# Where the block products stand in the output projection of a fused attention kernel

## The chip, the cores and the metric

The kernel runs on one core of a Trainium2 chip. The metric is the device time of one execution in microseconds (us). TensorE multiplies matrices, VectorE, ScalarE and GpSimd do elementwise work, and SyncE issues transfers (DMAs). The profile calls them PE (PEld for its weight loads), DVE, ACT, POOL and SP.

## The reference

Two sequences of 1024 tokens with 256 features go through an attention block and a linear layer, each with a residual and a layer norm. What matters here, shortened:

```python
q = rmsnorm(rope((h @ Wq_c @ Wq_up).reshape(b, t, 16, 128)))     # 16 heads
k_sw, v_sw = rmsnorm(rope(h @ Wk)), h @ Wv                       # one key and value head
ck = rmsnorm(h.reshape(b, t // 16, 16 * 256) @ W_comp)           # one key per block of 16 tokens
c_out = attend(q @ ck * scale, blocks before the token, sink, ck)      # ck is key and value
sw_out = attend(50 * tanh(q @ k_sw * scale / 50), last 64 tokens, sink, v_sw)
ao = c_out + sw_out
attn = (ao by 4 groups @ Wg).reshape(b, t, 1024) @ Wo
x1 = layernorm(x + attn)
out = layernorm(x1 + x1 @ ternary(weight).T + bias)
```

## The kernel before, in words

Wg and Wo are multiplied once into one matrix for each head, `Weff`, kept as a high and a low 16-bit part. For the block attention, the block values `ck` are multiplied by `Weff` ahead of the loop into `CW`, one row for each pair of block and head. So block attention adds to the projection as a product of the block probabilities with `CW`, and window attention as a product of its output `ao` with `Weff`.

The loop goes over 16 tiles of 128 tokens, eight of each sequence. It is a software pipeline written by hand: `all_steps` calls `step(i, front, mid, proj, ffn)` for i from -1 to 17 on every engine, and each engine works through its own instructions in program order. In step i, `front` prepares the queries of tile i + 1, `mid` does the attention of tile i, `proj` the projection of tile t = i - 1 and its first layer norm, and `ffn` the linear layer of tile i - 2. Semaphores join the engines.

TensorE in one middle step, in order:

1. the queries of tile i + 1 (L467);
2. the transposes of x1 of tile i - 2 (L549);
3. window scores (L576) in four products, with the linear layer of tile i - 2 (L556) after the second; they need the queries' transposes (`s_qt`) and the score banks that VectorE frees (`d_ao`);
4. block scores (L586, L590);
5. `project_high` (L629): 32 matmuls of the high part of `ao` of tile t with both parts of `Weff`;
6. `values(0)` (L658): eight products of window probabilities with values, two matrix instructions each. The first three need the mask of GpSimd (`g_mask`), those of pairs 0 and 6 on wait for ScalarE's block exponentials (`a_ec`), since they write into banks from which these read;
7. `project_low` (L637): 16 matmuls of the low part of `ao`;
8. `project_blocks` (L609): groups(t) = t % 8 + 1 products of a chunk of block probabilities `PcT` (128 rows, the last one 112) with the rows of `CW`, in 32-bit floats, two matrix instructions each;
9. `values(1)` (L658): the second value group;
10. `probs_T` (L676): transposes of the block probabilities of tile i, after VectorE's `query_rest`.

All projection products of a tile add up in the lower half of bank 7 of the accumulators. The signal `p_o` says that the sum is done; VectorE then computes y (L1118). In the last projection step (i = 16), which has no attention beside it, `project_blocks` already comes first.

VectorE in a middle step: sums of squares of the queries (L1010), second layer norm (L1018, L1020), rotation (L1028, L1029, L1051), the maxima of the block scores (L1039), scaling of the queries (L1060), `divide(0)` after the first value group (L1076, L1080, L1082, L1090), `query_rest` twice (L1104), y and its statistics (L1118 to L1128), `divide(1)` after the second value group. The last product of a `divide` signals `d_ao`.

ScalarE: tanh and exponentials of the window scores (L803, L807), 16 exponentials of the block scores, one for each head (L816), the high part of the queries (L698), the high part of `ao` (L698), the copy `PcT` of the transposed block probabilities (L698, signal `a_ct`), squares of the queries (L767).

GpSimd: the inverse roots for the query norm (L1207), the masks (L1201), the division of the block probabilities (L1215), the low part of `ao` (L1191, `output_low`) twice, and around them the first layer norm's end (L1222, L1226, L1230) and the second's (L1235). SyncE issues the transposing transfers of the queries (L359) and of `ao` (L369, signals `s_ah` and `s_al`), and the output.

Of the kernel before, what the change touches and what calls it, by code (L numbers as in the profile page):

```python
# [8 lines left out]
HEADS, D, QC = 16, 128, 64  # L9
# [4 lines left out]
P = 128  # L14
NT = BATCH * SEQ // P
SPREAD = 2.0 ** 3.5
TPB = SEQ // P
# [29 lines left out]
def build(nc, h, wqc, wqup, wk, wv, wcomp, qnw, knw, sink, wg, wo, fw, fb, rope_t, block_t, window_t, out):  # L47
# [8 lines left out]
    with ctx:  # L56
        def sb(name, shape, dt=f32):
            return ctx.enter_context(nc.sbuf_tensor(name, shape, dt))
# [6 lines left out]
        def sem(name):  # L65
            return ctx.enter_context(nc.semaphore(name))
# [17 lines left out]
        Weff = sb("Weff", [P, 2, HEADS, HID], f16)  # L84
        staged = sb("staged", [P, HEADS, HID])
        CW = sb("CW", [P, CHUNKS, HID])
# [15 lines left out]
        aoT = sb("aoT", [P, 2, 2, PAIRS, P], f16)  # L102
# [16 lines left out]
        def part(room, start, pattern, size=HEADS * D, **axes):  # L119
            return room[:, start:start + size].rearrange(pattern, **axes)  # L120
# [30 lines left out]
        PcT = part(room_wo, 1024, "p (a q) -> p a q", TPB * P, q=P)  # L151
# [13 lines left out]
        def bank(b, n=1):  # L165
            return PS[:, 512 * b:512 * (b + n)]
# [19 lines left out]
        s_cwa, s_cwd, s_cww, s_cwr = sem("s_cwa"), sem("s_cwd"), sem("s_cww"), sem("s_cwr")  # L186
# [5 lines left out]
        p_q, p_sw, p_cs, p_o, p_pv, p_ct, p_xt, p_f = (sem(n) for n in (  # L192
            "p_q", "p_sw", "p_cs", "p_o", "p_pv", "p_ct", "p_xt", "p_f"))
# [3 lines left out]
        a_sq, a_tanh, a_es, a_ec, a_qt, a_ct, a_at, a_xt = (sem(n) for n in (  # L197
            "a_sq", "a_tanh", "a_es", "a_ec", "a_qt", "a_ct", "a_at", "a_xt"))
# [14 lines left out]
        def ffn_bank(mid):  # L213

            return bank(7) if mid else bank(6)

        def wait(eng, s, value):

            if value > 0:
                eng.wait_ge(s, value)  # L220

        def groups(t):

            return t % TPB + 1
# [74 lines left out]
        def copied(eng, g):  # L299

            if g < 0:
                return
            if g in G_H:
                eng.wait_ge(s_hl, G_H.index(g) + 1)
                return
            if g in G_KV:
                n = G_KV.index(g)
                eng.wait_ge(s_kvd if n % 2 else s_kva, n // 2 + 1)
                return
            for first, n, at in ((G_XC, 4, 0), (G_KT, 5, 4)):  # L310
                if first <= g < first + n:
                    eng.wait_ge(s_lo, at + g - first + 1)
                    return
            if G_WE <= g < G_CW:
                eng.wait_ge(s_wl, g - G_WE + 1)
                return
            if G_CW <= g < G_FT:
                eng.wait_ge(s_cwa if by_scalar[g] else s_cwd,
                            sum(by_scalar[x] == by_scalar[g] for x in range(G_CW, g + 1)))
                return  # L320
            before = [x for x in range(G_CK, g + 1) if not (G_WE <= x < G_FT or G_XC <= x < G_XC + 4 or G_KT <= x < G_KT + 5)]
            eng.wait_ge(s_eva if by_scalar[g] else s_evd, sum(by_scalar[x] == by_scalar[g] for x in before))
# [69 lines left out]
        def _(pe):  # L392
# [49 lines left out]
            for m in range(BLK):  # L442
                for k in range(KC):
                    last = nc.tensor.matmul(b[:, 0:D], hB[:, k, m, :], wcomp_s[:, KC * m + k, :],
                                            start=m == k == 0, stop=m == BLK - 1 and k == KC - 1)
# [3 lines left out]
            for g in range(4):  # L449
                b = begin(G_XC + g)  # L450
                at = (g % 2) * 512
                for k in range(KC):
                    for n, (hp, wp) in enumerate(PARTS):
                        last = nc.tensor.matmul(b, wqc2[:, wp, k, :, :].rearrange("p r n -> p (r n)"),
                                                hT[hp][:, k, g // 2, at:at + 512],
                                                start=k == n == 0, stop=k == KC - 1 and n == 2)
# [21 lines left out]
            for g in range(4):  # L478
                b = begin(G_KT + g)
                for t in range(4):  # L480
                    last = nc.tensor.transpose(b[:, t * P:(t + 1) * P], K[:, 4 * g + t, :], ident[:, :])
# [6 lines left out]
            for g in range(8):  # L488
                b = begin(G_WG + g)
                for k in range(KC):  # L490
                    for f in range(2):
                        last = nc.tensor.transpose(b[:, (2 * k + f) * P:(2 * k + f + 1) * P],
                                                   wg_s[:, 2 * g + f, k * P:(k + 1) * P], ident[:, :])
# [44 lines left out]
            def step(i, front, mid, proj, ffn):  # L538
                if front:
                    t = i + 1  # L540
                    if t:
                        queries(t)
                if ffn:
# [4 lines left out]
                    for k in range(KC):  # L548
                        last = nc.tensor.transpose(ffn_bank(mid)[:, HID + k * P:HID + (k + 1) * P],  # L549
                                                   x1[:, k * P:(k + 1) * P], ident[:, :])  # L550
# [17 lines left out]
                if mid:  # L568
# [3 lines left out]
                    for u, b in enumerate((6, 4, 5, 6)):  # L572
                        wait(pe, *((a_tanh, 4 * i + 1) if u == 3 else (d_ao, 2 * i)))
                        c, hf = divmod(u, 2)
                        for n, (kp, qp) in enumerate(PARTS):
                            last = nc.tensor.matmul(bank(b), kT[:, kp, at + c * WIN:at + c * WIN + P],  # L576
                                                    qT[:, qp, 8 * hf:8 * hf + 8, c * WIN:(c + 1) * WIN],
                                                    start=n == 0, stop=n == 2)
# [5 lines left out]
                    for hf in range(2):  # L584
                        pe.wait_ge(a_tanh, 4 * i + 2 + hf)
                        nc.tensor.matmul(bank(4 + hf)[:, 0:8 * n], level[:, :], below[:, 8 * hf:8 * hf + 8, NBLK - n:],  # L586
                                         start=True, stop=True)
                        for hd in range(8):
                            for kp, qp in PARTS:
                                last = nc.tensor.matmul(bank(4 + hf)[:, hd * n:hd * n + n - 1],  # L590
                                                        qT[:, qp, 8 * hf + hd, :], ckTs[:, kp, first:first + n - 1],
                                                        start=False, stop=True, skip_group_check=True)
# [4 lines left out]
                    output_weights()  # L597
                o = bank(7)[:, 0:HID]

                def project_blocks(start, chunks):  # L600

                    if 0 in chunks:
                        pe.wait_ge(a_ct, t + 1)
                        if t == 0:
                            pe.wait_ge(s_cwr, 16)
                    end, last = groups(t) - 1, None
                    for g in chunks:
                        rows = P - HEADS if g == end else P
                        last = nc.tensor.matmul(o, PcT[0:rows, g, :], CW[0:rows, TPB * (t // TPB) + g, :],  # L609
                                                start=start and g == 0, stop=not start and g == end)  # L610
                    return last

                if proj:

                    t = i - 1
                    if i == 1:
                        copied(pe, G_FT)
                    wait(pe, d_y, t)
                    if ffn and mid:
                        pe.wait_ge(d_fr, t)  # L620
                    if not mid:
                        project_blocks(True, range(groups(t)))
                    pe.wait_ge(s_ah, 32 * t + 32)

                def project_high():

                    for hd in range(HEADS):
                        for wp in range(2):
                            last = nc.tensor.matmul(o, aoT[:, 0, hd % 2, hd // 2, :], Weff[:, wp, hd, :],  # L629
                                                    start=mid and hd == wp == 0, stop=False)  # L630
                    return last

                def project_low():

                    pe.wait_ge(s_al, 32 * t + 32)
                    for hd in range(HEADS):
                        last = nc.tensor.matmul(o, aoT[:, 1, hd % 2, hd // 2, :], Weff[:, 0, hd, :],  # L637
                                                start=False, stop=not mid and hd == HEADS - 1)
                    return last

                if proj and mid:
                    project_high()
                elif proj:
                    project_high()
                    project_low().then_inc(p_o, 1)

                def values(c):

# [16 lines left out]
                    value_weights()  # L665
                if proj and mid:
                    project_low()
                    project_blocks(False, range(groups(t))).then_inc(p_o, 1)
                if mid:
                    values(1)  # L670

# [9 lines left out]
                if mid:  # L681
# [4 lines left out]
                    probs_T(1)  # L686

            all_steps(step)


# [571 lines left out]
```

## Time and profile before

| | |
|---|---|
| median of 3 runs | 435.04 us (433.79 to 436.04) |
| the profiled execution | 433.26 us |
| its span in the profile | 431.3 us |
| mean granted TensorE clock | 0.966 of full speed |
| TensorE matmuls, busy | 374.5 us, 87% |
| VectorE busy | 339.8 us, 79% |
| GpSimd busy | 302.6 us, 70% |
| ScalarE busy | 275.1 us, 64% |

The busy time of an engine counts its instructions, not its waits. Setup ahead of the loop takes the first 77 us or so; the attention steps run from there to about 405 us, each 18.6 to 22.2 us long, and the rest is the last projection and linear layer. Matmuls are pipelined, so the first rows of two groups can overlap by a tenth or two of a microsecond; differences between starts are the safer measure.

### The profile page before, as it was taken

How to read it: one execution, taken by the hardware profiler on the slowest of the kernel's cores; microseconds unless marked ns; L12 is line 12 of the kernel's file. 1: busy time of each engine (PE TensorE's matmuls, PEld its weight loads, DVE VectorE, ACT ScalarE, POOL GpSimd, SP SyncE). 2: the span in 40 equal slices, each digit the busy share in tenths (PEclk: the TensorE clock that was granted, in tenths of full speed). 3: DMA queues.
4: the chain of work that ended last, by engine and by line, in shares of the span. 5: the costliest groups of instructions: out<-in, count | busy, mean ns of one | idle time of the engine just before them, and what ended most of it. 6: DMA issues, size and time to landing. Idle time of an engine off the chain costs nothing.

```text
span 431.3 us, 8663 instructions
## 1 busy us (share of the span) xinstructions
PE 374.5 (87%) x3111; PEld 305.3 (71%) x3111; DVE 339.8 (79%) x679; ACT 275.1 (64%) x802; POOL 302.6 (70%) x190
## 2 busy tenths in 40 slices
PE   6996798688898999999898999898999999888782
PEld 5994586476676868687877786776777687767671
DVE  3686798859989999998898889999898998952411
ACT  3558845948584957667676757685958595846100
POOL 1836180538777897979797969797978888776705
PEclk9998999969999999999999999999999999999785
DMA  7992006688768597859584767685776858492330
GB/s 249 300 268 94 1 0 99 247 241 100 123 76 134 98 139 96 123 109 124 99 116 91 105 108 109 112 112 108 101 130 82 145 87 133 87 126 47 56 55 24
DMA packets 148235, 50.19 MB, mean 116 GB/s; under 512 B 136545, under 2 KB 146785, under 8 KB 147937
## 3 DMA queue, kind: packets, MB, share of 16 engines
q1 hardware_dynamic: 147376, 49.31, 64.4%
q8 instruction: 25, 0.41, 0.4%
q10 hardware_dynamic: 816, 0.33, 0.3%
q14 instruction: 18, 0.14, 0.1%
HBM read 11.87 MB, written 4.19 MB: 37 GB/s over the span
## 4 chain that ended last, share of the span: by engine, by line
PE 30%; DVE 20%; ACT 17%; POOL 14%; issue 11%; DMA 4%; SPq 1%; POOLq 0%; ACTq 0%; DVEq 0%
ACT room_h L816 12%; PE PS L658 8%; POOL ao L1191 6%; PE PS L609 4%; PE PS L576 4%; DVE room_wg L1090 3%; DVE ao L1090 3%; PE PS L637 3%; PE PS L427 3%; PE PS L629 3%; POOL room_wo L1235 3%; DMA aoT<-ao 2%; DVE room_K L1039 2%; DVE room_K L1104 2%; PE PS L467 2%
## 5 line engine op out<-in xcount | busy, mean ns | idle before, releaser
L1191 POOL TENSOR_TENSOR ao<-room_wg,ao 128x1024 f16<-128x1024 f32 x32 | 68.2, 2133 | 24.8 <-ACT ao L698 17.8
L658 PE MATMUL PS<-V,room_wg 128*128 128x129 f32 x512 | 69.9, 288 | 14.9 <-ACT room_h L816 8.9
L658 PEld LDWEIGHTS PS<-V,room_wg 128*128 128x128 f32 x512 | 64.7, 200 | 20.7 <-ACT room_h L816 11.3
L1201 POOL TENSOR_TENSOR room_wg<-room_comp,keep 128x1024 f32<-128x1024 f32 x32 | 74.7, 2356 | 2.0 <-ACT room_comp L807 2.0
L816 ACT ACTIVATE room_h<-PS,room_K 128x8 f32<-128x8 f32 (+7 forms) x256 | 70.4, 361 | 2.6 <-DVE room_K L1039 2.3
L816 ACT ACTIVATION_READ_ACCUMULATOR room_h<-PS,room_K 128x1 f32 x256 | 61.8, 247 | 0.0
L629 PE MATMUL PS<-Weff,aoT 128*128 128x256 f16 x512 | 58.5, 273 | 2.5 <-DMA aoT<-ao 2.4
L1207 POOL TENSOR_TENSOR ny<-nx,nu 128x16 f32<-128x16 f32 x16 | 46.8, 2923 | 18.4 <-DVE nx L1012 18.3
L629 PEld LDWEIGHTS PS<-Weff,aoT 128*128 128x128 f16 x512 | 48.9, 97 | 8.5 <-issue 2.6
L576 PE MATMUL PS<-room_h,kT 128*128 128x512 f16 x192 | 46.3, 379 | 6.9 <-DVE room_wg L1090 6.6
L803 ACT ACTIVATE room_comp<-PS 128x512 f32<-128x512 f32 x64 | 37.4, 599 | 16.1 <-PE PS L576 15.9
L698 ACT ACTIVATE room_wo<-PS 128x128 f32<-128x128 f32 (+7 forms) x16 | 10.4, 651 | 49.3 <-PE PS L676 49.3
L1090 DVE TENSOR_TENSOR room_wg<-PS,r 128x768 f32<-128x768 f32 x64 | 41.0, 682 | 0.6
L467 PE MATMUL PS<-wqup_p,xcT 128*128 128x512 f32 x128 | 36.5, 421 | 4.3 <-POOL wqup_p L1162 3.7
L1010 DVE TENSOR_REDUCE ssq<-room_wg 128x8 f32<-128x1024 f32 x30 | 35.6, 1216 | 3.5 <-ACT room_wg L767 2.8
L1104 DVE TENSOR_TENSOR room_K<-PS,room_K 128x1024 f16<-128x1024 f32 x32 | 37.8, 1219 | 0.5
L1215 POOL TENSOR_TENSOR room_h<-room_h,room_K 128x112 f32<-128x112 f32 (+7 forms) x16 | 22.0, 1373 | 22.6 <-DVE room_K L1080 22.6
L1060 DVE TENSOR_TENSOR PS<-PS,ny 128x1024 f32<-128x1024 f32 x32 | 37.6, 1222 | 0.0
L576 PEld LDWEIGHTS PS<-room_h,kT 128*128 128x128 f16 x192 | 17.7, 97 | 27.9 <-issue 7.2
L609 PE MATMUL PS<-CW,room_wo 128*128 128x256 f32 (+1 forms) x144 | 35.5, 394 | 0.0
L698 ACT ACTIVATE room_K<-PS 128x1024 f16<-128x1024 f32 x32 | 32.5, 1117 | 2.2 <-DVE PS L1060 2.2
L767 ACT ACTIVATE room_wg<-PS 128x1024 f32<-128x1024 f32 x30 | 30.5, 1023 | 4.8 <-PE PS L467 4.6
(178 smaller groups left out, 759.5 us busy)
## 6 DMA issues: line engine op xcount, KB each, us to landing
H<-in_L_attn_h SPq DMA_DIRECT2D x4, 512.0 KB, 6.3
room_wg<-in_L_attn_Wg SPq DMA_DIRECT2D x1, 2048.0 KB, 12.6
cw_rows<-staged SPq DMA_DIRECT2D x1, 2048.0 KB, 6.4
CW<-cw_rows SPq DMA_DIRECT2D x1, 2048.0 KB, 7.9
out<-room_wo SPq DMA_DIRECT2D x16, 128.0 KB, 2.6
CW<-in_L_attn_Wq_up SPq DMA_DIRECT2D x2, 512.0 KB, 12.5
room_wo<-in_L_attn_Wo SPq DMA_DIRECT2D x1, 1024.0 KB, 13.8
room_h<-room_K SPq DMA_TRANSPOSE x64, 3.2
```

The lines of the kernel that those rows point to most:

```text
L467: last = nc.tensor.matmul(qbank(hf)[:, (n % 2) * 512:(n % 2 + 1) * 512], xcT[:, t * P:(t + 1) * P], wqup_p[:, w, n * 512:(n + 1) * 512], s ...
L576: last = nc.tensor.matmul(bank(b), kT[:, kp, at + c * WIN:at + c * WIN + P], qT[:, qp, 8 * hf:8 * hf + 8, c * WIN:(c + 1) * WIN], start=n ...
L609: last = nc.tensor.matmul(o, PcT[0:rows, g, :], CW[0:rows, TPB * (t // TPB) + g, :], start=start and g == 0, stop=not start and g == end)
L629: last = nc.tensor.matmul(o, aoT[:, 0, hd % 2, hd // 2, :], Weff[:, wp, hd, :], start=mid and hd == wp == 0, stop=False)
L658: last = nc.tensor.matmul(pv, Pm[:, c, 2 * pr:2 * pr + 2, :], V[:, 2 * i + c, :], start=True, stop=True)
L698: nc.scalar.activation(dst, src, ACT.Copy).then_inc(s, 1)
L816: last = nc.scalar.activation(Ec[:, 0:n, hd], bank(4 + hd // 8)[:, (hd % 8) * n:(hd % 8 + 1) * n], ACT.Exp, bias=mn[:, hd:hd + 1], accum_o ...
L1090: last = V_.tensor_tensor(o, pv, r, ALU.mult)
L1104: V_.tensor_tensor(qp[:, 1, heads, :], by_head(hf), qp[:, 0, heads, :], ALU.subtract).then_inc(d_ql, 1)
L1191: G.tensor_tensor(ao16[:, 1, :, c, :], ao[:, c, :, :], ao16[:, 0, :, c, :], ALU.subtract).then_inc(g_al, 1)
L1201: G.tensor_tensor(Pm[:, c, :, :], E[:, c, :, :], keep[:, :, :], ALU.mult).then_inc(g_mask, 1)
L1207: G.tensor_tensor(ny[:, 0:HEADS], nx[:, 0:HEADS], nu[:, 0:HEADS], ALU.pow).then_inc(g_rs, 1)
```

## The change

`project_blocks` loses its arguments and is called for every projection step at one place, ahead of the wait for the transposed `ao` (`s_ah`) and of `project_high`. It starts the accumulation in bank 7. `project_low` now always ends it, and signals `p_o`. In a middle step the order thus changes from high, values(0), low, blocks, values(1) to blocks, high, values(0), low, values(1). The block products' waits, for `a_ct` and once for the transfer of `CW`, move with them.

```diff
-                def project_blocks(start, chunks):
-
-                    if 0 in chunks:
-                        pe.wait_ge(a_ct, t + 1)
-                        if t == 0:
-                            pe.wait_ge(s_cwr, 16)
-                    end, last = groups(t) - 1, None
-                    for g in chunks:
-                        rows = P - HEADS if g == end else P
-                        last = nc.tensor.matmul(o, PcT[0:rows, g, :], CW[0:rows, TPB * (t // TPB) + g, :],
-                                                start=start and g == 0, stop=not start and g == end)
-                    return last
+                def project_blocks():
+
+                    pe.wait_ge(a_ct, t + 1)
+                    if t == 0:
+                        pe.wait_ge(s_cwr, 16)
+                    for g in range(groups(t)):
+                        rows = P - HEADS if g == groups(t) - 1 else P
+                        nc.tensor.matmul(o, PcT[0:rows, g, :], CW[0:rows, TPB * (t // TPB) + g, :],
+                                         start=g == 0, stop=False)
...
-                    if not mid:
-                        project_blocks(True, range(groups(t)))
+                    project_blocks()
                     pe.wait_ge(s_ah, 32 * t + 32)
...
                     for hd in range(HEADS):
                         for wp in range(2):
-                            last = nc.tensor.matmul(o, aoT[:, 0, hd % 2, hd // 2, :], Weff[:, wp, hd, :],
-                                                    start=mid and hd == wp == 0, stop=False)
-                    return last
+                            nc.tensor.matmul(o, aoT[:, 0, hd % 2, hd // 2, :], Weff[:, wp, hd, :],
+                                                    start=False, stop=False)
...
                         last = nc.tensor.matmul(o, aoT[:, 1, hd % 2, hd // 2, :], Weff[:, 0, hd, :],
-                                                start=False, stop=not mid and hd == HEADS - 1)
-                    return last
-
-                if proj and mid:
+                                                start=False, stop=hd == HEADS - 1)
+                    last.then_inc(p_o, 1)
+
+                if proj:
                     project_high()
-                elif proj:
-                    project_high()
-                    project_low().then_inc(p_o, 1)
+                    if not mid:
+                        project_low()
...
                 if proj and mid:
                     project_low()
-                    project_blocks(False, range(groups(t))).then_inc(p_o, 1)
                 if mid:
                     values(1)
```

## Rows read from the trace of the kernel before

**Rows 1.** The page: busy time by engine, with its share of the span.

```profile
PE 374.5 (87%) x3111; PEld 305.3 (71%) x3111; DVE 339.8 (79%) x679; ACT 275.1 (64%) x802; POOL 302.6 (70%) x190
```

**Rows 2.** TensorE's waits over the span: total us, times, longest.

```profile
PE PS L658 <- ACT room_h L816: 8.9, 10, 1.4
```

**Rows 3.** TensorE's timeline, step n = 2, second half: start, us, what, [idle].

```profile
281.56 1.46 PE L576 MATMUL PS<-room_h,kT 128*128 128x512 f16 x6 [0.44 <-DVE room_wg L1090]
...
286.38 3.65 PE L629 MATMUL PS<-Weff,aoT 128*128 128x256 f16 x32
290.09 1.61 PE L658 MATMUL PS<-V,room_wg 128*128 128x129 f32 x12
291.95 0.71 PE L658 MATMUL PS<-V,room_wg 128*128 128x129 f32 x4 [0.25 <-ACT room_h L816]
292.50 1.91 PE L637 MATMUL PS<-Weff,aoT 128*128 128x256 f16 x16
294.24 1.03 PE L609 MATMUL PS<-CW,room_wo 128*128 128x256 f32 x4
295.11 1.95 PE L658 MATMUL PS<-V,room_wg 128*128 128x129 f32 x16
...
301.25 1.02 PE L576 MATMUL PS<-room_h,kT 128*128 128x512 f16 x4 [0.44 <-DVE room_wg L1090]
```

**Rows 4.** The chain of the same step: start us, us, what.

```profile
291.95 0.73 PE PS L658 x4
...
295.66 1.21 DVE room_K L1104
...
298.22 0.14 DVE dn L1076 x2
```

**Rows 5.** GpSimd's timeline, same step.

```profile
301.19 2.14 POOL L1191 TENSOR_TENSOR ao<-room_wg,ao 128x1024 f16<-128x1024 f32 x1
```

**Rows 6.** TensorE's timeline, n = 4, first half.

```profile
161.59 3.65 PE L629 MATMUL PS<-Weff,aoT 128*128 128x256 f16 x32
...
167.48 0.71 PE L658 MATMUL PS<-V,room_wg 128*128 128x129 f32 x4 [0.67 <-ACT room_h L816]
...
176.79 1.46 PE L576 MATMUL PS<-room_h,kT 128*128 128x512 f16 x6 [0.44 <-DVE room_wg L1090]
```

**Rows 7.** TensorE's timeline, n = 6 and n = 7, first half.

```profile
208.72 0.71 PE L658 MATMUL PS<-V,room_wg 128*128 128x129 f32 x4 [1.15 <-ACT room_h L816]
...
218.73 1.46 PE L576 MATMUL PS<-room_h,kT 128*128 128x512 f16 x6
...
224.01 3.66 PE L629 MATMUL PS<-Weff,aoT 128*128 128x256 f16 x32
...
230.37 0.71 PE L658 MATMUL PS<-V,room_wg 128*128 128x129 f32 x4 [1.35 <-ACT room_h L816]
...
240.94 1.46 PE L576 MATMUL PS<-room_h,kT 128*128 128x512 f16 x6
```

**Rows 8.** Timeline of TensorE and its weight loads, n = 8.

```profile
245.83 3.65 PE L629 MATMUL PS<-Weff,aoT 128*128 128x256 f16 x32
...
251.11 0.52 PEld L658 LDWEIGHTS PS<-V,room_wg 128*128 128x128 f32 x4 [0.21 <-ACT room_h L816]
...
261.98 1.46 PE L576 MATMUL PS<-room_h,kT 128*128 128x512 f16 x6 [0.89 <-DVE room_wg L1090]
```

**Rows 9.** Timeline of all engines around the last attention step; then the window's clock.

```profile
394.89 0.71 PE L658 MATMUL PS<-V,room_wg 128*128 128x129 f32 x4 [1.35 <-ACT room_h L816]
...
402.20 0.23 DVE L1076 TENSOR_TENSOR dn<-PS,e 128x6 f32<-128x6 f32 x2 [0.30 <-PE PS L658]
...
405.33 0.66 PE L549 MATMUL PS<-ident,room_wo 128*128 128x128 f32 x2 [2.30 <-DVE room_wg L1090]
...
405.30:408.30 3.00, 2.49 (x6) 1.80 (x7) 0.00 (x0) 0.38 (x1) 3.00 (x2) 0.50 0.99 145
```

**Rows 10.** The chain ahead of the step with n = 8.

```profile
238.55 1.03 ACT room_wo L698
```

**Rows 11.** SyncE's timeline ahead of the loop.

```profile
83.04 0.38 SPq L380 DMA_DIRECT2D CW<-cw_rows  x1
```

**Rows 12.** The page's DMA issues: size, median us to landing.

```profile
CW<-cw_rows SPq DMA_DIRECT2D x1, 2048.0 KB, 7.9
```

**Rows 13.** The block products' line: ns min/median/max, first and last start.

```profile
L609 PE MATMUL PS<-CW,room_wo x144: 377/379/635, 109.9 to 413.3; 128*128 128x256 f32 x112, 112*128 112x256 f32 x32
```

## What the change was expected to do, before it was run

> **What bounds the kernel now.** I read the page first: TensorE is the busiest engine, 87% of the span [rows 1]. That would make it the bound, so I asked the waits, the chain and the timeline of one loop step which engine ends each stretch.
>
> The loop body has the same order on TensorE in each middle step: scores, high outputs (L629), first value group (L658), low outputs (L637), block products (L609), second value group (L658), transposes, queries, next scores. I call the first matmul of the scores T, and the last four matmuls of the first value group V. V waits for ScalarE's 16 exponentials: 8.9 us of idle in ten steps [rows 2]. The change wants that idle time. n is the number of chunks of block products in a step; it runs 1 to 8 and again 1 to 7 over the 15 middle steps, and 8 once more in the last.
>
> Take a step with n = 2 [rows 3]. T is at 281.56, the high outputs start at 286.38, the free twelve value matmuls at 290.09, V at 291.95 after 0.25 us of idle, low outputs at 292.50, block products at 294.24, the second value group at 295.11, next T at 301.25, after idle of 0.44 behind VectorE. So V's start to the next T is 9.30 us. TensorE's own work after V takes only 0.55 + 1.74 + 0.87 + 1.95 = 5.1 of it, with transposes and queries behind that.
>
> The chain of the same step shows who fills the 9.30 [rows 4]: VectorE's divisions start when V is done, then two query remainders (the second at 295.66), then y and its statistics from 296.87, then the second division from 298.22 (V + 6.27), whose end frees the score banks. VectorE works in program order, so the remainders and y, which need nothing of V, stand behind the first division. GpSimd has a twin of this chain, which reaches its second subtraction at 301.19 [rows 5]. The loop is therefore closed through V, twice: V, divisions, next scores, exponentials, V.
>
> With n = 4 the figure is the same: 176.79 - 167.48 = 9.31 [rows 6]. With n = 6 it is 218.73 - 208.72 = 10.01, with n = 7 240.94 - 230.37 = 10.57 [rows 7], with n = 8 261.98 - 251.11 = 10.87 [rows 8]. There the block products push the second value group past VectorE's readiness. So above 9.30 there is slack between V and next T: 0.71, 1.27, 1.57; for n = 5 I take 0.35, the middle of 0 and 0.71.
>
> **The change, part by part.**
>
> Removed: nothing. Added: no instruction. The same matmuls run with other start and stop flags. In the last step, the order was already blocks, high, low; nothing changes there.
>
> Moved: n chunks, two array instructions each. For n = 2 they hold TensorE 295.11 - 294.24 = 0.87, so 0.434 per chunk [rows 3].
>
> (a) What they gain: the second value group comes right behind the low outputs, so it is no longer 0.434n behind. y's result is signalled as much sooner. Where VectorE is not ready, and that is so up to n = 4, this gives nothing. Above that it can give back only the slack above.
>
> (b) What they cost: V comes behind them. From the start of the high outputs TensorE needs 3.49 for the 32 high matmuls: 16 of the same shape take 294.24 - 292.50 = 1.74 (290.09 - 286.38 = 3.71 holds a wait for the mask). The twelve free value matmuls need between 1.34 and 1.46: three quarters of the second group's 1.95, with or without the 0.17 by which such a row outlasts its last start (1.91 against 1.74). I take 1.38. So 4.87 before V [rows 3]. V's delay is 0.434n minus the cover, where the cover is V's start less the start of the high outputs less 4.87:
> - n = 2: 291.95 - 286.38 - 4.87 = 0.70, delay 0.17 [rows 3]. In the first half one such step waits for the outputs' transfer ahead of the high outputs, which hides the 0.87: delay 0.
> - n = 4: 167.48 - 161.59 - 4.87 = 1.02, delay 0.71 [rows 6].
> - n = 7: 230.37 - 224.01 - 4.87 = 1.49, delay 1.55 [rows 7].
> - n = 8: 251.11 - 245.83 - 4.87 = 0.41, delay 3.06 [rows 8]. The exponentials there are those of a new sequence, with one chunk, and end early.
> - n = 3, 5, 6 by the straight line between these: 0.44, 0.99, 1.27. n = 1: 0.43 is below the 0.6 to 0.7 of cover at n = 2, delay 0.
>
> (c) Net of (a) and (b), delay less slack: n = 2: 0 and 0.17; n = 3: 0.44 twice; n = 4: 0.71 twice; n = 5: 0.64 twice; n = 6: 0.56 twice; n = 7, first half: 0.28; n = 8: 1.49. Sum 0.17 + 0.88 + 1.42 + 1.28 + 1.12 + 0.28 + 1.49 = 6.6.
>
> (d) The last middle step (n = 7) has no query remainders on VectorE. V at 394.89, the second division at 402.20, V + 7.31 [rows 9]. After the change V is at 396.4. The second value group ends some 4.3 behind (0.55 + 1.74 + 1.95), so the division starts at 400.7, a gain of 1.5. But the transpose at 405.33 also needs x1 from GpSimd, which follows V through the first subtraction; an estimate by the n = 2 step, where the next T, 0.87 behind that transpose, is V + 9.30, is V + 8.43 = 404.85. Gain 0.5.
>
> (e) The waits that move forward. The copy of the block probabilities was made on ScalarE at 238.55, within 1.03 us, for a step whose outputs start at 245.83 [rows 8, 10]: 6 us early, cost nothing. The transfer of CW is issued at 83.04 and lands in 7.9 us, so by 91 [rows 11, 12]. The first block product runs at 109.9 [rows 13]; 7.7 us earlier (high outputs, values, low outputs by rows 3) there are still 11 us spare, nothing. The waits for y and for the bank's other half stood here already. SyncE's wait for the projection's end only comes true sooner; no transfer is issued in another order, and no instruction changes place on SyncE's or GpSimd's queue.
>
> Sum: 6.6 - 0.5 = +6.1. The profiled execution took 433.26 (span 431.3), so 439.4; it lies 1.8 below the median of 435.04. On the median: 441.1.
>
> Bounds: 3.49 and 1.38 may each be wrong by 0.1; over 11 delayed steps that is 2.2 either way. The last step's gain is between 0 and 1.5. The query transposes, 4.4 us behind the remainders (T 301.25 less 296.88) [rows 3, 4], ride with V too; in heavier steps they could take 0.3 more, 2 in all. So 438 to 445.
>
> **Rivals.**
>
> R1, faster: TensorE is the bound, and every idle stretch that is filled is time won. For it: 87% busy, and above n = 4 the second value group does end last [rows 1, 7]. V's idle on that path is 1.15 at n = 6 and 1.35 at n = 7 [rows 7] and 0.91 at n = 5 (midway to the 0.67 of n = 4 [rows 6]), each twice, 6.8 us: 428. It decides if VectorE, after V, could be ready for the second group within 4.3 us. Rows 4 show 6.27, against it. Chance 0.06. The Trainium skill (Perfetto Trace Analysis, "Optimization Strategies") has this rule: keep the matmul engine as highly used as can be, and find what blocks it. By that rule the answer is about 428; this trace has the busiest engine off the loop that closes, so I give it little.
>
> R2, no change or little: next T hangs not on V but on the exponentials, through ScalarE's query copies and the remainders, which start at about V's time in any case. Then delays below 1 us vanish and only n = 6 to 8 remain: 435 to 438. Against it: the distance 9.30 at n = 2 and 9.31 at n = 4, though V's idle differs. Chance 0.12, half of it within 0.5%.
>
> R3, much slower: the idle moves to the stretches before the transposes and before next T, and the clock falls there. In the last step TensorE was idle for 2.30 us ahead of 405.33, and the granted clock was then 0.50, the 1.2 GHz level [rows 9]. The new gaps by my working: 0.7 between the second value group (V + 4.24) and the remainders' end (V + 4.92), what transposes and queries leave free up to V + 8.43, and the 0.44 ahead of T that the step with n = 2 has today. None of them reaches 2.30 alone. If it fell in three steps, 2 to 3 us each: 448. The Trainium skill (TensorE: Matmul & The Clock Gate, "What's actually happening") says that the gate goes by how busy the engine has been recently; the row at 0.50 agrees. Chance 0.05.
>
> **How the numbers follow.** My forecast, 0.77, is 441.1 with 438 to 445 of its own. 0.5% is 2.2 us, about what a measurement can tell, so slower begins at 437.2. Slower: 0.77 + 0.05 + half of R2, 0.06, less a little for a smaller sum, 0.85. Same 0.09, faster 0.06. The range 437 to 445 leaves out R1, R3 and most of R2.
>
> **What would show it.** The block products should stand ahead of the high outputs, and V's idle should be gone in every step above n = 1. V to next T should be 9.3 in all middle steps, n = 8 included. T to V should grow most at n = 8, from 10.2 to 13.2. VectorE's idle before its first division should grow, and its wait for the end of the block products should be gone. I am wrong if V to T falls below 9.0, if V doesn't move, or if the clock is below full in the loop.

## The result, and the profile after

The changed kernel takes 441.23 us (median of 6 runs, 438.98 to 441.88) against 434.42 us for the kernel before, measured beside it (median of 6, 432.15 to 437.7). The ratio of the means is 1.0143, with a 95% interval of 1.0096 to 1.0191: slower, clear of the 0.5% that I took for the limit. The profiled execution took 441.88 us with a span of 439.9, against 431.3 before.

The page's busy times after (each engine's busy us, share of the span, instructions) are nearly those of [rows 1]. TensorE is busy 5.6 us longer with the same matmuls. 2.5 of them lie outside the stretch from the second attention step to the last, where more of its work ran at the lower clock. 3.1 lie inside it, where the granted clock is 1.00 in both kernels: the durations of the single matmuls add up to the same there (631.2 and 631.7 us), but they overlap less. VectorE and GpSimd do what they did before, in a longer span.

```profile
PE 380.1 (86%) x3111; PEld 305.7 (69%) x3111; DVE 341.0 (78%) x679; ACT 276.2 (63%) x802; POOL 302.6 (69%) x190
```

TensorE's waits after (total us, times, longest) answer to [rows 2]. The wait for the exponentials, 8.9 us in ten steps, has no row any more: that idle time was indeed filled. It turned up again ahead of other work, which now waits for VectorE and GpSimd. Three rows of the kernel before, and then four of the changed one:

```profile
PE PS L549 <- POOL room_wo L1226: 9.7, 8, 3.7
PE PS L658 <- DVE room_wg L1090: 2.0, 1, 2.0
PE PS L676 <- DVE room_K L1104: 0.7, 2, 0.4
...
PE PS L549 <- POOL room_wo L1219: 14.6, 13, 3.7
PE PS L576 <- DVE room_wg L1083: 7.2, 15, 1.2
PE PS L652 <- DVE room_wg L1083: 5.4, 16, 2.0
PE PS L669 <- DVE room_K L1097: 5.1, 14, 0.4
```

The scores' own wait for VectorE (L576) had 6.6 us before. In these four kinds of wait TensorE is idle 13.3 us longer than before.

(In the changed kernel L607 is the block products, L625 the high outputs, L632 the low ones, L652 both value groups, L669 the transposes of the block probabilities.)

TensorE's timeline of the step with n = 8 answers to [rows 8] (start, us, what, idle before it in brackets):

```profile
244.85 1.46 PE L576 MATMUL PS<-room_h,kT 128*128 128x512 f16 x6 [0.44 <-DVE room_wg L1083]
...
249.57 3.70 PE L607 MATMUL PS<-CW,room_wo 128*128 128x256 f32 x16
253.11 3.66 PE L625 MATMUL PS<-Weff,aoT 128*128 128x256 f16 x32
256.60 1.95 PE L652 MATMUL PS<-V,room_wg 128*128 128x129 f32 x16
258.39 1.91 PE L632 MATMUL PS<-Weff,aoT 128*128 128x256 f16 x16
260.53 2.02 PE L652 MATMUL PS<-V,room_wg 128*128 128x129 f32 x16 [0.23 <-DVE room_wg L1083]
262.92 0.30 PE L669 MATMUL PS<-ident,room_h 128*128 128x128 f32 x1 [0.37 <-DVE room_K L1097]
262.97 2.09 PE L467 MATMUL PS<-wqup_p,xcT 128*128 128x512 f32 x8
266.27 0.44 PE L549 MATMUL PS<-ident,room_wo 128*128 128x128 f32 x2 [1.21 <-POOL room_wo L1219]
267.15 1.46 PE L576 MATMUL PS<-room_h,kT 128*128 128x512 f16 x6 [0.44 <-DVE room_wg L1083]
```

The reader is to see three things. The first value group runs as sixteen matmuls in one piece, so V, its last four, waits for nothing; V starts 0.55 ahead of the low outputs (as 291.95 stands to 292.50 in [rows 3]), at 257.84. I take V from the low outputs in every step of both kernels; where V did not wait, its own record is 0.10 later. T to V is 12.99, against 10.17 before. And V to the next T is 9.31, against 10.87: the second value group ends early, and TensorE then waits four times, 0.23, 0.37, 1.21 and 0.44 us.

VectorE in the same stretch shows who fills the 9.31. After 3.26 us of idle it divides, makes the query remainders, y and its statistics, and the second division, with no gap from 258.59 on. Before (the first row below), the same engine waited 1.03 us for the block products ahead of y.

```profile
257.07 0.48 DVE L1118 SCALAR_TENSOR_TENSOR room_wo<-PS,o_inv,H 128x256 f32<-128x256 f32 x1 [1.03 <-PE PS L609]
...
258.59 0.23 DVE L1069 TENSOR_TENSOR dn<-PS,e 128x6 f32<-128x6 f32 x2 [3.26 <-PE PS L652]
...
260.42 2.36 DVE L1097 TENSOR_TENSOR room_K<-PS,room_K 128x1024 f16<-128x1024 f32 x2
262.69 0.47 DVE L1111 SCALAR_TENSOR_TENSOR room_wo<-PS,o_inv,H 128x256 f32<-128x256 f32 x1
...
264.02 0.22 DVE L1069 TENSOR_TENSOR dn<-PS,e 128x6 f32<-128x6 f32 x2
```

By the starts of the score matmuls in both timelines, each middle step compares so (us; two values are first and second half, "foreseen" is part (c) of the prediction):

| n | T to V before | after | V to next T before | after | step longer by | foreseen |
|---|---|---|---|---|---|---|
| 1 | 9.41, 10.28 | 9.43, 10.29 | 9.22, 9.30 | 9.24, 9.31 | 0.04, 0.02 | 0 |
| 2 | 10.70, 10.39 | 10.53, 10.50 | 9.31, 9.30 | 9.31, 9.31 | -0.17, 0.12 | 0, 0.17 |
| 3 | 10.57, 10.65 | 10.98, 10.98 | 9.30, 9.30 | 9.31, 9.31 | 0.42, 0.34 | 0.44 |
| 4 | 10.82, 10.82 | 11.47, 11.47 | 9.31, 9.30 | 9.31, 9.30 | 0.65, 0.65 | 0.71 |
| 5 | 11.06, 11.06 | 11.95, 11.96 | 9.64, 9.58 | 9.31, 9.31 | 0.56, 0.63 | 0.64 |
| 6 | 11.23, 11.29 | 12.48, 12.48 | 10.01, 10.00 | 9.31, 9.30 | 0.55, 0.49 | 0.56 |
| 7 | 11.63 | 13.12 | 10.58 | 9.30 | 0.21 | 0.28 |
| 8 | 10.17 | 12.99 | 10.87 | 9.31 | 1.26 | 1.49 |

Their sum is 5.77: from the second attention step's T to the last one's, the loop takes 290.87 us instead of 285.10. The other 2.8 us of the 8.6 between the two spans lie outside: 1.55 ahead of the loop (its first T is at 79.07 instead of 77.52), 0.1 in its first step, which has no projection, and 1.18 from the last T on.

The last attention step is the one that I had not foreseen rightly. Its first timeline rows, and then the windows of the 4 us ahead of its T and of the 3 us behind (columns: stretch, length, busy time of PE, PEld, DVE, ACT and POOL, granted clock, share of the DMAs, GB/s):

```profile
389.80 0.69 PE L549 MATMUL PS<-ident,room_wo 128*128 128x128 f32 x2 [2.39 <-POOL room_wo L1219]
390.67 2.70 PE L576 MATMUL PS<-room_h,kT 128*128 128x512 f16 x6 [0.19 <-DVE room_wg L1083]
...
386.67:390.67 4.00, 1.42 (x9) 0.82 (x8) 3.69 (x12) 1.07 (x2) 3.25 (x5) 0.89 0.65 119
390.67:393.67 3.00, 3.00 (x9) 1.46 (x10) 0.00 (x0) 1.09 (x3) 3.00 (x2) 0.57 1.00 144
```

This step has no queries to make for a next tile, so the idle time ahead of the x1 transposes is one piece of 2.39 us. The granted clock fell to its lower level, 1.2 GHz, and six score matmuls occupy 2.70 us instead of 1.46. T to V is 14.37 in that step, 1.25 more than the 13.12 that the blocks explain.

### The profile page after: what moved, and what is told of

It reads as the page before. It is cut to its first block, busy times and chain, and to the rows that moved or that the text cites. A ratio compares the mean times of both kernels' runs of the same rounds, so it can differ in the third digit from the quotient of the medians.

```text
span 439.9 us, 8662 instructions
## 1 busy us (share of the span) xinstructions
PE 380.1 (86%) x3111; PEld 305.7 (69%) x3111; DVE 341.0 (78%) x679; ACT 276.2 (63%) x802; POOL 302.6 (69%) x190
## 4 chain that ended last, share of the span: by engine, by line
PE 46%; DVE 24%; issue 14%; POOL 6%; ACT 5%; DMA 3%; POOLq 0%; SPq 0%; ACTq 0%; DVEq 0%
PE PS L625 10%; PE PS L576 10%; PE PS L652 7%; PE PS L607 5%; DVE room_wg L1083 5%; DVE room_K L1097 4%; DVE ao L1083 4%; PE PS L590 4%; PE PS L556 3%; PE PS L427 2%; ACT room_h L809 2%; DMA room_h<-room_K 2%; DMA CW<-in_L_attn_Wq_c 1%; DVE bns L1114 1%; DVE room_wo L1111 1%
## 5 line engine op out<-in xcount | busy, mean ns | idle before, releaser
L652 PE MATMUL PS<-V,room_wg 128*128 128x129 f32 x512 | 67.5, 287 | 9.2 <-DVE room_wg L1083 5.4
L652 PEld LDWEIGHTS PS<-V,room_wg 128*128 128x128 f32 x512 | 62.9, 200 | 14.0 <-issue 9.4
L625 PE MATMUL PS<-Weff,aoT 128*128 128x256 f16 x512 | 58.5, 272 | 0.0
L625 PEld LDWEIGHTS PS<-Weff,aoT 128*128 128x128 f16 x512 | 49.9, 98 | 8.0 <-DMA aoT<-ao 0.4
L576 PE MATMUL PS<-room_h,kT 128*128 128x512 f16 x192 | 47.5, 386 | 7.2 <-DVE room_wg L1083 7.2
L576 PEld LDWEIGHTS PS<-room_h,kT 128*128 128x128 f16 x192 | 17.8, 98 | 29.3 <-issue 11.3
L607 PE MATMUL PS<-CW,room_wo 128*128 128x256 f32 (+1 forms) x144 | 36.8, 403 | 0.0
L691 ACT ACTIVATE ao<-room_wg 128x1024 f16<-128x1024 f32 x16 | 16.9, 1057 | 28.3 <-DVE room_wg L1083 28.3
```

Source lines behind the costliest of these rows:

```text
L652: last = nc.tensor.matmul(pv, Pm[:, c, 2 * pr:2 * pr + 2, :], V[:, 2 * i + c, :], start=True, stop=True)
L691: nc.scalar.activation(dst, src, ACT.Copy).then_inc(s, 1)
```

## The experiments

Three quantities serve all runs: T to V, V to next T, and L, the time from the second attention step's T to the last one's (285.10 before, 290.87 after). Some expectations use F, which counts from the first attention step and so holds a step that varied between 19.7 and 21.0 us from trace to trace, whatever the kernel.

**The gain of the late stretch alone.**

```diff
                 if proj and mid:
-                    project_low()
-                    project_blocks(False, range(groups(t))).then_inc(p_o, 1)
+                    project_low().then_inc(p_o, 1)
```

> Built on the kernel before; the block products of the 15 middle steps are left out (the last step keeps its own), so block attention is missing from 15 projections. 64 chunks, 27.8 us of TensorE work, are gone. Let F be the time from the first score matmul of the first attention step to that of the last one: 305.7 us before, 311.6 after. Theory (the loop closes through the gated value matmuls V and VectorE): only the slack between V and the next scores comes back, 0.34 + 0.70 + 1.28 + 1.57 + 0.28 + 0.70 = 4.9, so F = 300.9, V to next scores 9.3 in every step, about 1% faster in all. Rival (TensorE is the bound): most of the 27.8 us comes back, F below 290.

Measured: one execution of 429.21 us, L = 280.23, so 4.9 us less than before; V to next T is 9.29 to 9.30 in all steps with a next one (9.22 in the first). F was 300.28. The run took 27.8 us of TensorE work out of the loop, which became 4.9 us shorter. The rival is refuted: TensorE, at 87% the busiest engine of [rows 1], does not bound the loop. TensorE simply waits, as in the step with n = 8:

```profile
251.92 1.91 PE L637 MATMUL PS<-Weff,aoT 128*128 128x256 f16 x16
254.06 2.02 PE L658 MATMUL PS<-V,room_wg 128*128 128x129 f32 x16 [0.23 <-DVE room_wg L1089]
256.45 0.30 PE L675 MATMUL PS<-ident,room_h 128*128 128x128 f32 x1 [0.37 <-DVE room_K L1103]
256.51 2.09 PE L467 MATMUL PS<-wqup_p,xcT 128*128 128x512 f32 x8
259.80 0.44 PE L549 MATMUL PS<-ident,room_wo 128*128 128x128 f32 x2 [1.20 <-POOL room_wo L1225]
```

These are the gaps of the changed kernel, to 0.01 us. So its late stretch is already as short as if there were no block products at all. The last attention step shows the same likeness: 2.39 us idle ahead of the x1 transposes, as in the changed kernel, and T to V 12.76 instead of 11.64, with the clock fallen.

**The cost of the early place alone.**

```diff
-                    if not mid:
-                        project_blocks(True, range(groups(t)))
+                    project_blocks(True, range(groups(t)))
...
-                                                    start=mid and hd == wp == 0, stop=False)
+                                                    start=False, stop=False)
```

> Built on the kernel before; in the middle steps the block products run ahead of the high outputs and again behind the low outputs, so they are added twice. This is the cost of the early place without its gain. Theory: the delays of V add in full to every step, 10.5 us by the 14 delays measured in the changed kernel, F = 316.2, and V to next scores stays as in the kernel before (9.3 to 10.9). So the changed kernel's +5.9 would be +10.5 of this run and -4.9 of the run without products. Rival (part of V's delay is absorbed where VectorE waits anyway): F near 311.6, no worse than the changed kernel.

Measured: one execution of 443.35 us, F = 316.57, L = 296.81, 11.7 above the kernel before. T to V is that of the changed kernel within 0.02 in twelve of the 14 steps, and V to next T that of the kernel before within 0.06 in all but two. The two are in the second half, n = 1 (V to next T 10.00 instead of 9.30, and T to V 10.54) and n = 4 (9.60), 1.2 us together. In both, the next scores waited for the transposing transfer of the queries, 1.14 and 0.74 us. No run shows whether the doubled work brought that wait. Without the 1.2 us 10.5 remain, as forecast. TensorE's timeline of the step with n = 8 has both copies, and nothing idle up to the next x1 transposes:

```profile
250.77 3.70 PE L609 MATMUL PS<-CW,room_wo 128*128 128x256 f32 x16
254.31 3.66 PE L628 MATMUL PS<-Weff,aoT 128*128 128x256 f16 x32
257.81 1.95 PE L657 MATMUL PS<-V,room_wg 128*128 128x129 f32 x16
259.59 1.91 PE L636 MATMUL PS<-Weff,aoT 128*128 128x256 f16 x16
261.34 3.62 PE L609 MATMUL PS<-CW,room_wo 128*128 128x256 f32 x16
264.80 1.95 PE L657 MATMUL PS<-V,room_wg 128*128 128x129 f32 x16
```

The two runs split the change: +10.5 for the place ahead of V (11.7 with those two waits), -4.9 for the place given up, together +5.6, and the changed kernel shows +5.8.

**The clock in the last attention step.** Eight matmuls whose results nothing reads (the filler) go into the changed kernel:

```diff
                     if t:
                         queries(t)
+                elif mid:
+                    for w in range(8):
+                        nc.tensor.matmul(bank(w % 2), xcT[:, i * P:(i + 1) * P], wqup_p[:, 0, 0:512], start=True, stop=True)
                 if ffn:
```

> The changed kernel, with eight added matmuls into an idle bank at the start of the last attention step, where no queries are left to make; their results are not used. They fill part of the 2.39 us idle ahead of the x1 transposes. Theory: the extra 1.25 us of that step in the changed kernel (scores to V 14.37 instead of 13.1) is the granted clock that fell to its lower level over that idle time; here it stays at the upper one, scores to V 13.1, 1.2 us less in all, F unchanged at 311.6. Rival (the step is late for another reason, a transfer or VectorE): scores to V stays at 14.4.

Measured: one execution of 433.94 us. L = 290.76 (the expectation's F varied with the first step: 310.43). T to V in the last attention step is 13.12. The gap ahead of the transposes is 0.56 now, and the scores run at full clock:

```profile
382.91 2.09 PE L545 MATMUL PS<-wqup_p,xcT 128*128 128x512 f32 x8
385.55 0.44 PE L552 MATMUL PS<-ident,room_wo 128*128 128x128 f32 x2 [0.56 <-POOL room_wo L1222]
386.43 1.45 PE L579 MATMUL PS<-room_h,kT 128*128 128x512 f16 x6 [0.43 <-DVE room_wg L1086]
```

The whole was 7.9 us shorter than the changed kernel's profiled execution. Only 1.25 of that is this step's T to V. 3.1 lie ahead of the loop, 1.1 in its first step and 2.4 behind V of the last step, where the block products of the last projection ran part of their time at the higher clock. One execution does not tell how much of the 2.4 the filler earned.

**The same two kernels once more**, for a second trace each.

> The kernel before once more, for a second trace. Theory: the loop repeats to a tenth, the span of one execution to the next differs ahead of it and behind it; F (first score matmul of the first attention step to that of the last) 305.7, from the second step on 285.1, and the granted clock is at its upper level in the last attention step. Rival (the loop itself varies from one execution to the next by microseconds, so the 5.9 us between the two first traces are partly chance): F differs by more than 1 us from 305.7 behind the first step.

> The changed kernel once more, for a second trace. Theory: from the second attention step to the last 290.8 us again, V to next scores 9.3 in every step. In the last attention step the clock falls again after 2.4 us of idle (scores to V 14.4), if the fall belongs to that idle time; if it was an accident of one execution, scores to V is 13.1.

Measured: 430.37 us with L = 284.84, and 440.65 us with L = 290.74. So the loop repeats within 0.3 us, and the difference in it is 5.8 and 5.9 us. F of the kernel before was 304.59, more than 1 us off, but through the first step alone. After, T to V in the last attention step is 14.38 again. The first expectation missed one thing: the clock fell there in the kernel before too, with its usual gaps of 1.08 and 0.89 us, and T to V was 13.32 instead of 11.64:

```profile
379.79 0.44 PE L549 MATMUL PS<-ident,room_wo 128*128 128x128 f32 x2 [1.08 <-POOL room_wo L1226]
381.12 2.55 PE L576 MATMUL PS<-room_h,kT 128*128 128x512 f16 x6 [0.89 <-DVE room_wg L1090]
```

The fall in this place is therefore a matter of the execution in the kernel before (one trace of two; the kernel with doubled products has the same two gaps, and there it did not come). It came in both traces of the changed one.

**The held-up instruction on VectorE.** In the last attention step of the changed kernel one tiny instruction of VectorE took 2.03 us, in both its traces. It took 2.02 us without the block products and with the filler, too, each time 0.13 us behind the start of GpSimd's subtraction. It delays the second division to V + 5.78. GpSimd's first subtraction runs beside it. The two rows, VectorE's and GpSimd's:

```profile
408.88 2.03 DVE L1121 TENSOR_SCALAR nx<-mv 128x2 f32<-128x2 f32 x1
408.75 2.14 POOL L1184 TENSOR_TENSOR ao<-room_wg,ao 128x1024 f16<-128x1024 f32 x1 [0.16 <-ACT ao L691]
```

On top of the filler, GpSimd is made to wait:

```diff
                     if c == 0:
                         pool.wait_ge(a_at, i + 1)
+                        if i == NT - 1:
+                            pool.wait_ge(d_nl, i)
```

> The changed kernel with the added matmuls of warm_gap, and in the last attention step GpSimd's first output subtraction waits for VectorE's variance instruction (L1121 of the changed kernel), which took 2.03 us there and 0.17 us in all other steps. Theory: it is held up because GpSimd's subtraction starts 0.13 us ahead of it, and it ends when that ends; with the wait it takes 0.17 us, the second division starts at V + 4.8 instead of V + 5.8, and the x1 transposes at V + 8.4 instead of V + 8.9, held by GpSimd now. Rival (the instruction waits for its own inputs): it takes 2 us again.

Measured: one execution of 438.22 us, L = 290.77. The instruction takes 0.17 us, the second division starts at V + 4.75, the x1 transposes at V + 8.33 instead of V + 8.90:

```profile
407.04 0.17 DVE L1124 TENSOR_SCALAR nx<-mv 128x2 f32<-128x2 f32 x1
407.95 0.23 DVE L1072 TENSOR_TENSOR dn<-PS,e 128x6 f32<-128x6 f32 x2 [0.74 <-PE PS L655]
407.34 2.13 POOL L1189 TENSOR_TENSOR ao<-room_wg,ao 128x1024 f16<-128x1024 f32 x1 [0.59 <-ACT ao L694]
```

So it was not waiting for its inputs, but for GpSimd's instruction that had started 0.13 us ahead of it. That the whole became shorter by it is not shown: from the last T to the end it was 46.2 us here and 45.6 with the filler alone, and in the tail here the last matmuls ran at the lower clock.

**Only as many chunks as the idle time covers**, built on the kernel before:

```diff
+                LEAD = {5: 1, 6: 2, 7: 3, 8: 1}
...
-                    if not mid:
-                        project_blocks(True, range(groups(t)))
+                    lead = LEAD.get(groups(t), 0) if mid else groups(t)
+                    if lead:
+                        project_blocks(range(lead))
...
-                    project_low()
-                    project_blocks(False, range(groups(t))).then_inc(p_o, 1)
+                    last = project_low()
+                    if lead < groups(t):
+                        last = project_blocks(range(lead, groups(t)), True)
+                    last.then_inc(p_o, 1)
```

> Built on the kernel before; only as many chunks as the idle time ahead of V covers go ahead of the high outputs (1 of 5, 2 of 6, 3 of 7, 1 of 8; none of 1 to 4), the others stay behind the low outputs. Theory: V moves by less than 0.1 us in every step, and V to next scores falls to 9.3 to 9.4 with 5, 6 and 7 chunks and by 0.4 with 8, so F = 302.0 and the whole 4 to 5 us below the kernel before, ratio about 0.989. Rival (any product ahead of the high outputs delays V): F above 305.7. Rival (what V to next scores loses is taken by GpSimd's chain): F = 305.

Measured: 429.44 us against 432.32, ratio 0.9945 (0.9907 to 0.9984). F = 302.11, L = 281.14, 4.0 less than before. T to V is that of the kernel before within 0.2 in every step up to the last, V to next T is 9.3 for 5, 6 and 7 chunks and 10.44 for 8. TensorE's timeline of the step with n = 7 has three chunks ahead and four behind, and no wait for the exponentials:

```profile
222.52 1.54 PE L611 MATMUL PS<-CW,room_wo 128*128 128x256 f32 x6
223.90 3.66 PE L632 MATMUL PS<-Weff,aoT 128*128 128x256 f16 x32
227.39 2.20 PE L661 MATMUL PS<-V,room_wg 128*128 128x129 f32 x16
229.42 1.91 PE L640 MATMUL PS<-Weff,aoT 128*128 128x256 f16 x16
231.17 1.89 PE L611 MATMUL PS<-CW,room_wo 128*128 128x256 f32 x8
232.90 1.95 PE L661 MATMUL PS<-V,room_wg 128*128 128x129 f32 x16
```

The loop came out as forecast, the whole ratio nearer to 1 than the 0.989 that I expected, which lies just outside its interval. In the last attention step the clock had fallen behind a gap of 1.69 us, T to V 13.33. That asked for the filler beside it.

> The split kernel with the eight added matmuls at the start of the last attention step. Theory: steps 1 to 14 as in split (F 302.1), and the last attention step's scores to V falls from 13.3 to 11.6 since the granted clock stays at its upper level; 1.7 us below split, ratio to the kernel before about 0.988. Rival (the fall in that step is not from the idle time): no gain over split.

Measured: 426.66 us against 433.99, ratio 0.9845 (0.9796 to 0.9895). L = 281.30, T to V in the last attention step 11.65. The distance to the split kernel's first ratio was more than that step explains, so three kernels were measured side by side on one chip.

> The kernel before with only the eight added matmuls at the start of the last attention step. In the second trace of the kernel before, the clock fell in that step as well (scores to V 13.3 instead of 11.6). Theory: here scores to V is 11.6, the loop is otherwise that of the kernel before (285 us from the second step's scores to the last's), and the gain is that of a fall that comes in some executions only: 0 to 1.7 us, ratio 0.996 to 1.000. Rival (the filler is worth more, as the split kernel with it was 1% faster against its before than the split kernel without it was against its own): ratio near 0.99.

> The split kernel again, beside the one with the added matmuls on one chip. Theory: 3.8 us less in the loop and about 1 us behind it than the kernel before, ratio 0.989, which lies inside its first interval (0.991 to 0.998) only by a hair outside; it should come out between 0.987 and 0.993.

> The split kernel with the added matmuls again. Theory: 0 to 1.7 us below the split kernel of the same call, ratio to before 0.985 to 0.990. Rival (the first ratio, 0.9845, and that of split, 0.9945, differ by what the filler does): a full 1% below the split kernel of the same call.

Measured against a kernel before of 433.62 us: the filler alone 0.9963 (0.9928 to 0.9997), the split alone 0.9865 (0.9814 to 0.9916), both 0.9881 (0.9833 to 0.993), 428.91 us. The filler's rival falls: on one chip split and split with filler are the same within their intervals. The split alone came out a little below the 0.987 to 0.993 that I expected. Its second trace has L = 281.99, with the clock fallen again (T to V 13.33); 0.8 us of it is one step with n = 3 whose next scores waited for the queries' transfer, V to next T 10.08. The split is what makes the kernel faster: 0.55% and 1.35% in its two measurements, against a loop that is 3.1 to 4.0 us (0.7 to 0.9% of the whole) shorter. Of the filler I can say that it kept T to V of that step at 11.64 or 11.65 in its three traces without the full move, not that it makes the whole faster.

## Why the prediction was right, and where it was not

The forecast was 441.1 us, slower by 6.1; measured are 441.23 and, between the two medians measured side by side, +6.8. By its own steps:

- **The loop closes through V.** Shown by three kernels: V to next T is 9.3 with the blocks early (after), absent (no products) and split (but for n = 8, 10.44, where seven chunks stay behind), and the products' absence gains only 4.9 us. Where the late products stay too, so that nothing is gained, the delays of V reach the next step in full (+10.5). Rival R1, that TensorE bounds, is refuted, and with it the 428 us that I drew from the rule of the Trainium skill (Perfetto Trace Analysis, "Optimization Strategies") to keep the matmul engine as highly used as can be. The wait at the gate was filled, yet TensorE's busy share went from 87% to 86%. So the runs speak against taking a filled wait for a busier engine, not against the rule.
- **(a), the gain.** Forecast as the slack above 9.30, 4.9 with (c)'s figures in all (0.35 twice, 0.71 twice, 1.27, 1.57 make 4.96). Measured 4.8 by the table and 4.9 by the run without products.
- **(b), V's delay.** Forecast as 0.434 per chunk less the cover. The form was right, and three sizes were a little off. TensorE needs 4.73 from the start of the high outputs to V (12.99 less 8.26 for n = 8), where I had 4.87; that makes the cover 0.14 larger. The block products take 0.43 per chunk and some 0.09 once (3.54 for n = 8), which takes most of that back: n = 4 came out at 0.65 instead of 0.71. And with n = 8 they start 4.72 behind T, where the high outputs had started 4.89 behind it; with the other two that makes 2.82 instead of 3.06. These, and chance differences in the two steps with n = 2 (0.2 us below the forecast together), are most of the 0.9 us between 6.6 and 5.8.
- **(c), the sum over the middle steps.** 6.6 forecast, 5.8 and 5.9 measured in the two pairs of traces.
- **(d), the last attention step, missed.** I had it gain 0.5. From its T to the end of the span it lost 1.2. The forecast left out two things. The clock: rival R3 looked at each gap of an ordinary step and found none of 2.3 us, but this step has no queries between its transposes and those of x1, and its gap became 2.39; that cost 1.25, and with the filler it was not lost. And VectorE's small instruction, held 1.86 us by GpSimd, which moved the x1 transposes from V + 8.3 to V + 8.9, where I had V + 8.4. I had also written that the second value group follows the low outputs at once; VectorE's first division still holds its banks for 0.23 us, in every step (of no cost where VectorE is last anyway).
- **(e), the moved waits.** No wait of the block products for `a_ct` or for the transfer has a row; nothing was lost there.
- **R3**, the clock in the loop, did not come: from the second attention step to the last the granted clock was 1.00 before and after.
- **R2** is refuted by n = 3 and n = 4, where delays of 0.33 to 0.65 came through to within 0.02.

So errors of -0.9 in the loop and +1.7 in the last step partly cancel, and that is luck. What is left of them, 0.8, is about the distance from the forecast +6.1 to the measured +6.8. That 441.1 so nearly meets 441.23 is luck once more: the forecast started from 435.04, and the kernel before measured 434.42 beside the changed one. What lies ahead of the loop varied by up to 4.9 us between the traces (first T at 76.0 to 80.9).

## What to carry to other kernels

Ask of an engine's idle time what the engine does right behind it: work pulled into the gap ahead of a wait costs nothing only up to the cover, the time by which the gate is later than the engine; every chunk beyond it moves the gated instruction, and all that follows it in other engines' program order. Then read the distance from that instruction to the next turn in the cheapest step: it is the floor, and only what steps have above it can be won. Here both numbers came out of starts in one timeline and said how many chunks to move: one to three, not all. Steps at the loop's end, where a stage of the pipeline is missing, need a working of their own.

## What the runs showed of the hardware

- The granted clock fell around the last attention step's T according to the idle time ahead of it. With 2.39 us in one piece it fell in three traces of three (changed kernel twice, no products once), and the next 3 us ran at 0.57 of full. With 1.69 us it fell in two of two (split). With 1.08 and 0.89 us, and the x1 transposes between them, it fell in one of three (kernel before twice, doubled products once). With the filler it fell in none of five. In the changed kernel TensorE did nothing but transposes between the second value group and that T. The Trainium skill (TensorE: Matmul & The Clock Gate, "What's actually happening") says that the point of the change varies from run to run, since it depends on where the work meets a window that runs freely. It says so of the rise; a fall that comes in one execution and not in the next, as here, agrees.
- A VectorE instruction on 128 x 2 elements took 2.03 us instead of 0.17 where GpSimd's subtraction of 128 x 1024 had started 0.13 us before it, and 0.17 again once GpSimd was made to start later. The Trainium skill (SBUF — State Buffer, "SBUF: two separate sides") describes it: the two engines share one pair of ports, and of a GpSimd instruction and a VectorE instruction that needs that pair, the one that starts first holds it for its whole length. That the small instruction needs the pair no row shows by itself; it is inferred from the delay. The trace agrees to 0.02 us: the small instruction ended at 410.91, GpSimd's at 410.89.
